# Narrowing attention score products to the array rows of one head

## The chip, the cores and the metric

The kernel runs on all 8 cores of one Trainium2 chip. Each core works on one of eight sequences, and no core needs another. The time is that of the slowest core, in microseconds (us) on the device.

## What is computed

Each sequence has 512 tokens of width 128. The whole is a feed-forward block, an attention layer with a gated feed-forward of its own, and the first block again:

```
x = x + 0.5 * ffn(layernorm(x))
x = x + attn(layernorm(x))
x = x + 0.5 * ffn(layernorm(x))

def attn(x):                                   # 16 heads of 8 features
    h = rms_norm(x) * norm1
    q, k, v = rope(h @ wq.T), rope(h @ wk.T), h @ wv.T
    scores = q @ k.T / sqrt(8), causal
    ctx = softmax(scores) @ v
    y = x + ctx @ wo.T
    h2 = rms_norm(y) * norm2
    return y + (silu(h2 @ w1.T) * (h2 @ w3.T)) @ w2.T
```

The change touches only `scores`, and the row maxima that the softmax needs.

## The kernel before

The 512 tokens are four tiles of 128. The 16 heads are four groups of four, and each head of a group owns a slot of 32 partitions (`SLOT`): high and low parts of q or k, and columns for the row maximum. `qT[:, c]` holds the transposed queries of group c, 128 partitions by 512 queries. `kz[:, 4*c + r]` holds the transposed keys of one head, again 128 partitions by 512 keys, but with zeros outside the slot of head r (`act_k`, `dve_k` write it, one scaled copy for each head). So a product over all 128 partitions gives the scores of one head alone.

Two kinds of product are made from these.

- `pe_max` (L850): queries of one tile as weights, keys as the moving operand, giving queries by keys, only to find each row's maximum. A second product (L852, bf16, the identity times a mask) adds the causal mask. `max_units` cuts a group into 11 units: tile 0 with four heads at once, tile 1 with two heads twice, tiles 2 and 3 with one head four times each. VectorE reduces each (L859) from a ring of three PSUM banks, 2, 3 and 4. When a group's maxima are known, `dve_max_parts` writes them beside the queries, and `pe_mT` transposes again (L823), so that the maximum is subtracted within the product.
- `pe_scores` (L890): keys as weights, queries moving, giving keys by queries. `UNITS` has ten units for a group, each filling one bank: units 0 to 3 are head 0 to 3 with keys 0 (512 columns), units 4 to 7 are a head's keys 1 (384 columns) and keys 3 (128), units 8 and 9 are keys 2 of two heads (256 columns each). ScalarE takes the exponential of each (L901) from banks 5 and 6, in the last group from four banks. GpSimd masks the diagonal blocks (L912).

The context products (`pe_context`, L924) multiply the exponentials by the values: 16 weight columns for each head, written to the 32 partitions of its slot.

TensorE's order is written out by hand. Group 0's 11 maximum units come first, with sets of four transposes between them; then three units of group 1, the transposes of group 0's maxima, and three more units. After this every score unit is followed by one maximum unit of the next groups (`next_max`), the last one of a group by two, until the 44 are used up during group 2. The transposes for the next group's maxima stand ahead of unit 8 (`MT_BEFORE`), the context of the group before stands behind unit 5 (`CONTEXT_AT`), and its transposes behind unit 9. Group 3 has no maxima left to run beside. In group 0 the transposes of qT 3 stand behind unit 1.

Of the kernel before, what the change touches and what calls it, by code (L numbers as in the profile page):

```python
# [27 lines left out]
P = 128  # L28
NCORES, S, D = 8, 512, 128
# [6 lines left out]
HG = 4  # L36
NG = NH // HG
SLOT = P // HG
# [469 lines left out]
def max_units(g):  # L508

    heads = [4, 2, 1, 1]  # L510
    return [(i, r, heads[i]) for i in range(NT) for r in range(0, HG, heads[i])]
# [36 lines left out]
def build(nc, x_in, ffn_w12, ffn_h, ffn_w3, ffn_scales, ffn_s3, attn_qkvo, attn_w13, attn_w2, attn_norms,  # L548
          tables, out):
    with ExitStack() as ctx:  # L550
# [3 lines left out]
        def sb(name, shape, dt):  # L554
            return ctx.enter_context(nc.sbuf_tensor(name, shape, dt))
# [31 lines left out]
        qT = sb("qT", [P, NG, S], F32R)  # L587
# [13 lines left out]
        kz = wide[:, :].rearrange("p (h s) -> p h s", h=NH)  # L601
# [242 lines left out]
        def pe_max(pe, c, unit):  # L844

            i, r0, n = unit
            width = (i + 1) * P
            bank = X.pe_take(pe, (c, unit))
            heads = bank[:, 0:n * width].rearrange("p (h k) -> p h k", h=n)
            pe.matmul(heads, qT[:, c, i * P:(i + 1) * P], kz[:, HG * c + r0:HG * c + r0 + n, 0:width],  # L850
                      start=True, stop=False)
            pe.matmul(heads[:, :, i * P:width], ident16[:, :], mask16[:, :].unsqueeze(1).to_broadcast([P, n, P]),  # L852
                      start=False, stop=True).then_inc(X.filled, 1)
# [20 lines left out]
        def score_bank(n):  # L874
            banks = LAST_SCORE_BANKS if n >= NU * (NG - 1) else SCORE_BANKS
            return banks[n % len(banks)]

        def pe_scores(pe, c, u):
            n = NU * c + u
            bank = score_bank(n)  # L880
            before = max((m for m in range(n) if score_bank(m) == bank), default=None)
            if before is not None:
                pe.wait_ge(exps, before + 1)
            elif c == NG - 1:
                X.wait_read(pe, (c, max_units(c)[-1]))
            if u == 0:
                M.wait_read(pe, ("mT", c))
            bank = psum[:, bank, :]
            for r, j, col in UNITS[u]:
                last = pe.matmul(bank[:, col:col + S - j * P if j != 3 else S], kz[:, HG * c + r, j * P:(j + 1) * P],  # L890
                                 qT[:, c, j * P:S], start=True, stop=True)
            last.then_inc(scores, 1)

        def act_exp(act, c, u):
# [121 lines left out]
        with nc.Block() as block:  # L1016
# [243 lines left out]
            def _(pe):  # L1260
# [51 lines left out]
                for n, unit in enumerate(max_units(0)):  # L1312
                    pe_max(pe, 0, unit)
                    if n in later:
                        pe_columns(pe, [later[n]])
# [3 lines left out]
                def next_max(n):  # L1319
                    for c, unit in islice(ahead, n):  # L1320
                        if unit == max_units(c)[0]:
                            M.wait_read(pe, ("qT", c))
                        pe_max(pe, c, unit)
# [4 lines left out]
                for c in range(NG):  # L1328
                    for u in range(NU):
                        if u == MT_BEFORE and c + 1 < NG:  # L1330
                            pe_mT(pe, c + 1)
                        pe_scores(pe, c, u)
                        if c == 0 and u == 1:
                            pe_columns(pe, [("qT", 3)])
                        if c > 0 and u == CONTEXT_AT:
                            pe_group_context(pe, c - 1)
                        if 0 < c < NG - 1 and u == CONTEXT_READ_AT + 2:
                            pe_ctxT(pe, c - 1)
                        next_max(2 if u == NU - 1 else 1)
# [91 lines left out]
```

## Time and profile before

| | us |
|---|---|
| median of 3 runs | 149.18 (148.95 to 149.3) |
| the profiled execution, own time | 149.17 |
| its span, slowest core (core 1) | 147.3 |
| spans of all cores | 145.5 to 147.3 |
| PE, ACT, DVE busy | 129.9, 88.4, 81.5 |
| maximum products L850, 44 | 18.0 busy |
| score products L890, 64 | 17.9 busy |
| reductions L859, 44 | 25.7 busy |
| exponentials L901, 40 | 22.2 busy |

PE is TensorE's matmuls, PEld its weight loads, DVE VectorE, ACT ScalarE. Matmuls overlap in their pipeline and their ends are modelled, so the distance from one start to the next says more than the duration of one. A timeline row gives start, duration, engine, line, operation, result and operands, shape, how many instructions are merged, and in brackets the idle time before. The share by engine of the chain that ended last tells which engine's work sets the end.

### The profile page before, as it was taken

Reading aid. Unit: us, or ns where it says so; the run is one execution under the profiler, and the core shown is the slowest. Engines: PE = TensorE matmul, PEld = TensorE weight load, DVE = VectorE, ACT = ScalarE, POOL = GpSimd, SP = SyncE. Lnnn points to the kernel's source line nnn. Section 1 sums busy time; section 2 is a strip of 40 time slices with the busy share of each in tenths; the row PEclk is TensorE's granted clock in tenths of the full one; section 3 lists DMA queues with packets and bytes.
Section 4 is the critical chain, followed back from the end, with each engine's and each line's share of the span. In section 5 each row is a group of like instructions: output and inputs, shape, how many; then the busy total and the mean of one; then the engine's idle time right before and its main releaser. Section 6 shows DMA issues by size and latency. Waiting matters only on the chain.

```text
span 147.3 us, 3260 instructions; the slowest of 8 cores (145.5 to 147.3 us)
## 1 busy us (share of the span) xinstructions
PE 129.9 (88%) x920; PEld 97.4 (66%) x920; DVE 81.5 (55%) x207; ACT 88.4 (60%) x196; POOL 35.6 (24%) x66
## 2 busy tenths in 40 slices
PE   4696799999888799999999999697699987999992
PEld 1264498899744465567557565445399755999992
DVE  1629567554488479989848911023564767453011
ACT  4034699652466599488728759673352258997520
POOL 6316640000445900013305114230300123300000
PEclk9999999999999999999999999999999999999999
DMA  4767204530100000000000000000000000000002
GB/s 104 173 220 206 85 7 99 117 105 12 64 0 2 0 4 2 0 0 0 2 4 0 0 4 0 0 4 0 2 0 4 0 0 7 0 4 4 4 0 71
DMA packets 2612, 4.84 MB, mean 33 GB/s; under 512 B 672, under 2 KB 1056, under 8 KB 2592
## 3 DMA queue, kind: packets, MB, share of 16 engines
q1 hardware_dynamic: 2448, 4.56, 11.4%
q8 instruction: 13, 0.21, 0.6%
q14 instruction: 7, 0.06, 0.1%
q10 hardware_dynamic: 144, 0.01, 0.1%
HBM read 4.30 MB, written 0.26 MB: 31 GB/s over the span
## 4 chain that ended last, share of the span: by engine, by line
PE 75%; issue 7%; DVE 7%; ACT 6%; DMA 2%; POOL 1%; DVEq 0%; ACTq 0%; POOLq 0%
PE psum L413 19%; PE psum L890 9%; PE psum L447 8%; PE psum L850 7%; PE psum L924 6%; PE psum L311 5%; PE psum L302 4%; PE psum L823 4%; PE psum L852 2%; ACT wide L835 2%; DMA x<-in_x 2%; PE psum L327 2%; PE psum L766 2%; PE psum L722 1%; PE psum L251 1%
## 5 line engine op out<-in xcount | busy, mean ns | idle before, releaser
L413 PE MATMUL psum<-wide,h 128*128 128x256 f32 x256 | 32.0, 285 | 0.8 <-issue 0.5
L413 PEld LDWEIGHTS psum<-wide,h 128*128 128x128 f32 x256 | 31.0, 192 | 1.6 <-issue 1.6
L859 DVE TENSOR_REDUCE neg_max<-psum 128x1 f32<-128x384 f32 (+3 forms) x44 | 25.7, 637 | 4.8 <-PE psum L852 4.3
L901 ACT ACTIVATE place<-psum 128x512 f32<-128x512 f32 x40 | 22.2, 616 | 9.8 <-PE psum L890 9.5
L850 PE MATMUL psum<-wide,qT 128*128 128x512 f32 (+1 forms) x44 | 18.0, 427 | 0.7 <-ACT qT L829 0.4
L912 POOL TENSOR_SCALAR_AFFINE_SELECT place<-place 128x512 f32<-128x512 f32 x16 | 10.0, 635 | 35.6 <-ACT place L901 35.6
L890 PE MATMUL psum<-qT,wide 128*128 128x384 f32 (+2 forms) x64 | 17.9, 356 | 0.5 <-ACT place L901 0.2
L722 PE MATMUL psum<-zero 128*128 128x512 bf16 x44 | 13.0, 421 | 2.0 <-DVE ones L1155 2.0
L183 POOL TENSOR_TENSOR ln_factor<-ln_base,exponent 128x2 f32<-128x2 f32 x8 | 5.6, 694 | 32.2 <-DVE ln_base L163 31.9
L437 ACT ACTIVATE hy<-psum,scales 128x256 f32<-128x256 f32 x16 | 7.6, 476 | 9.2 <-PE psum L413 8.9
L890 PEld LDWEIGHTS psum<-qT,wide 128*128 128x128 f32 x64 | 10.3, 192 | 3.4 <-issue 3.1
L852 PE MATMUL psum<-mask,ident 128*128 128x128 bf16 (+2 forms) x44 | 11.2, 254 | 0.0
L924 PE MATMUL psum<-place,V 128*16 128x256 f32 (+3 forms) x144 | 9.8, 404 | 1.1 <-ACT ctxs L941 1.1
L455 DVE TENSOR_TENSOR x<-x,psum 128x256 f32<-128x256 f32 x6 | 2.5, 421 | 14.3 <-PE psum L447 14.3
L311 PE MATMUL psum<-place,raw_w 128*128 128x256 f32 x32 | 8.0, 388 | 2.5 <-DVE hf L357 2.2
L850 PEld LDWEIGHTS psum<-wide,qT 128*128 128x128 f32 x44 | 8.3, 189 | 2.7 <-issue 2.5
L430 DVE TENSOR_TENSOR wide<-g,wide 128x256 fp32r<-128x256 f32 x16 | 6.7, 424 | 5.9 <-ACT g L424 5.9
L835 ACT ACTIVATE wide<-psum,tables 128x512 fp32r<-128x512 f32 x14 | 8.6, 714 | 1.7 <-PE psum L823 1.7
L335 ACT ACTIVATE g<-psum,scales 128x256 f32<-128x256 f32 x16 | 7.3, 466 | 3.6 <-PE psum L311 2.1
L380 POOL TENSOR_TENSOR wide<-hf,wide 128x256 fp32r<-128x256 f32 x10 | 7.1, 729 | 9.2 <-ACT wide L341 9.2
L357 DVE SCALAR_TENSOR_TENSOR hf<-psum,scales,g 128x256 f32<-128x256 f32 x16 | 7.5, 480 | 2.9 <-ACT g L335 2.2
L852 PEld LDWEIGHTS psum<-mask,ident 128*128 128x128 bf16 x44 | 4.2, 96 | 7.0 <-issue 5.4
(112 smaller groups left out, 206.8 us busy)
## 6 DMA issues: line engine op xcount, KB each, us to landing
raw_h<-in_ffn_h SPq DMA_DIRECT2D x4, 512.0 KB, 5.6
raw_w<-in_ffn_w SPq DMA_DIRECT2D x2, 256.0 KB, 4.0
place<-in_attn_w SPq DMA_DIRECT2D x2, 256.0 KB, 4.0
x<-in_x SPq DMA_DIRECT2D x1, 256.0 KB, 3.0
w<-in_ffn_w SPq DMA_DIRECT2D x1, 256.0 KB, 2.7
wa<-in_attn_qkvo SPq DMA_DIRECT2D x1, 256.0 KB, 3.6
iw<-in_attn_w SPq DMA_DIRECT2D x1, 256.0 KB, 2.6
out_x<-x SPq DMA_DIRECT2D x2, 128.0 KB, 1.7
```

The costliest lines, as they stand in the source:

```text
L311: pe.matmul(bank, w[:, c * P:(c + 1) * P], self.b.xTw[:, j], start=True, stop=True).then_inc(self.ring.filled, 1)
L413: last = pe.matmul(bank, w[:, k, cols], self.b.H[:, j, src, k, dp], start=(k == 0 and dp == HI), stop=(k == KC - 1 and dp == LO))
L447: last = pe.matmul(bank[:, i * P:(i + 1) * P], self.b.hy[:, j, k, i * P:(i + 1) * P], w[:, k, :], start=(k == 0 and i == 0), stop=(k == KC ...
L722: pe.matmul(psum[:, bank, :], zeros.to_broadcast([P, P]), zeros.to_broadcast([P, S]), start=True, stop=True)
L835: last = act.activation(kz[:, HG * c + r], M.bank(("kT", c)), ACT.Copy, scale=rows[:, r:r + 1])
L850: pe.matmul(heads, qT[:, c, i * P:(i + 1) * P], kz[:, HG * c + r0:HG * c + r0 + n, 0:width], start=True, stop=False)
L852: pe.matmul(heads[:, :, i * P:width], ident16[:, :], mask16[:, :].unsqueeze(1).to_broadcast([P, n, P]), start=False, stop=True).then_inc(X ...
L859: v.tensor_reduce(neg_max[:, c % 2, i, r0:r0 + n], seen, AX_X, ALU.max, negate=True).then_inc(X.read["dve"], 1)
L890: last = pe.matmul(bank[:, col:col + S - j * P if j != 3 else S], kz[:, HG * c + r, j * P:(j + 1) * P], qT[:, c, j * P:S], start=True, sto ...
L901: act.activation(PT[:, c % 2, u], psum[:, score_bank(n), :], ACT.Exp, scale=SCALE).then_inc(exps, 1)
L912: g.affine_select(out=view, in_=view, compare_op=ALU.is_ge, fill=0.0, base=0, pattern=[[0, HG], [1, P]], channel_multiplier=-1).then_inc(m ...
L924: last = pe.matmul(psum[SLOT * r:SLOT * r + NV, bank, first:past], V[:, j, HG * c + r, :], PT[:, c % 2, u, at + first:at + past], start=(j ...
```

## The change

Where a product concerns one head, its operands are cut to the 32 partitions of that head's slot; for two heads (query tile 1) to their 64. The partitions left out hold zeros in `kz`. The products with keys 2 keep all 128 partitions, since two heads share a bank there. Mask products are unchanged, and so is the order.

```diff
@@ pe_max
             heads = bank[:, 0:n * width].rearrange("p (h k) -> p h k", h=n)
-            pe.matmul(heads, qT[:, c, i * P:(i + 1) * P], kz[:, HG * c + r0:HG * c + r0 + n, 0:width],
+            slots = slice(SLOT * r0, SLOT * (r0 + n))
+            pe.matmul(heads, qT[slots, c, i * P:(i + 1) * P], kz[slots, HG * c + r0:HG * c + r0 + n, 0:width],
                       start=True, stop=False)
@@ pe_scores
             for r, j, col in UNITS[u]:
-                last = pe.matmul(bank[:, col:col + S - j * P if j != 3 else S], kz[:, HG * c + r, j * P:(j + 1) * P],
-                                 qT[:, c, j * P:S], start=True, stop=True)
+                slot = slice(SLOT * r, SLOT * (r + 1)) if j != 2 else slice(0, P)
+                last = pe.matmul(bank[:, col:col + S - j * P if j != 3 else S], kz[slot, HG * c + r, j * P:(j + 1) * P],
+                                 qT[slot, c, j * P:S], start=True, stop=True)
```

## Rows read from the trace of the kernel before

**Rows 1.** The page, chain that ended last: shares of the span by engine.

```profile
PE 75%; issue 7%; DVE 7%; ACT 6%; DMA 2%; POOL 1%; DVEq 0%; ACTq 0%; POOLq 0%
```

**Rows 2.** Busy time by stretch, core 1: bounds, length, engines (instructions), clock, DMA.

```profile
61.80:73.50 11.70, 11.35 (x66) 7.74 (x65) 10.29 (x21) 9.17 (x17) 2.99 (x5) 1.00 0.00 1
```

**Rows 3.** Timeline of PE, one round of score, maximum and mask products.

```profile
63.35 0.47 PE L890 MATMUL psum<-qT,wide 128*128 128x512 f32 x1
...
63.67 0.40 PE L850 MATMUL psum<-wide,qT 128*128 128x512 f32 x1
...
63.90 0.23 PE L852 MATMUL psum<-mask,ident 128*128 128x128 bf16 x1
...
63.95 0.47 PE L890 MATMUL psum<-qT,wide 128*128 128x512 f32 x1
```

**Rows 4.** Timeline of the weight loads, the same round.

```profile
63.91 0.20 PEld L890 LDWEIGHTS psum<-qT,wide 128*128 128x128 f32 x1
64.03 0.19 PEld L850 LDWEIGHTS psum<-wide,qT 128*128 128x128 f32 x1
```

**Rows 5.** Timeline of DVE, two unbroken runs of reductions.

```profile
52.61 6.36 DVE L859 TENSOR_REDUCE neg_max<-psum 128x4 f32<-128x512 f32 x11 [1.29 <-PE psum L852]
...
66.78 6.32 DVE L859 TENSOR_REDUCE neg_max<-psum 128x4 f32<-128x512 f32 x10
```

**Rows 6.** Timeline of ACT, an unbroken run of exponentials.

```profile
88.41 4.06 ACT L901 ACTIVATE place<-psum 128x512 f32<-128x512 f32 x8
```

**Rows 7.** Timeline of PE, from the score products into the context of group 0.

```profile
73.17 0.48 PE L890 MATMUL psum<-qT,wide 128*128 128x384 f32 x2
73.57 2.35 PE L924 MATMUL psum<-place,V 128*16 128x512 f32 x32
```

**Rows 8.** Timeline of the weight loads, out of that context.

```profile
75.85 0.19 PEld L850 LDWEIGHTS psum<-wide,qT 128*128 128x128 f32 x1 [0.42 <-issue]
76.19 0.10 PEld L852 LDWEIGHTS psum<-mask,ident 128*128 128x128 bf16 x1 [0.15 <-issue]
```

**Rows 9.** Timeline of PE and its loads, into the flag products.

```profile
22.05 0.52 PE L413 MATMUL psum<-wide,h 128*128 128x256 f32 x3
...
22.50 0.14 PEld L698 LDWEIGHTS psum<-inexact,ones 128*1 128x1 f32 x4
```

**Rows 10.** Timeline of PE ahead of the first score product.

```profile
51.80 0.47 PE L850 MATMUL psum<-wide,qT 128*128 128x512 f32 x1 [0.35 <-ACT qT L829]
...
53.05 0.60 PE L823 MATMUL psum<-ident,kx 128*128 128x128 f32 x4
53.45 0.41 PE L850 MATMUL psum<-wide,qT 128*128 128x384 f32 x1
...
57.03 0.47 PE L850 MATMUL psum<-wide,qT 128*128 128x512 f32 x1
...
57.38 0.48 PE L850 MATMUL psum<-wide,qT 128*128 128x512 f32 x1
...
61.79 0.48 PE L890 MATMUL psum<-qT,wide 128*128 128x512 f32 x1
```

**Rows 11.** Timeline of PE, first and last of seven longer steps.

```profile
64.50 0.23 PE L852 MATMUL psum<-mask,ident 128*128 128x128 bf16 x1
64.67 0.47 PE L890 MATMUL psum<-qT,wide 128*128 128x384 f32 x2
...
82.39 0.23 PE L852 MATMUL psum<-mask,ident 128*128 128x128 bf16 x1
82.56 0.41 PE L890 MATMUL psum<-qT,wide 128*128 128x384 f32 x1
```

**Rows 12.** Core 4 by stretch, then PE timelines of core 4 and core 1.

```profile
9.00:10.00 1.00, 1.00 (x3) 0.67 (x3) 0.00 (x0) 0.47 (x1) 0.00 (x0) 0.50 1.05 389
...
10.47 1.83 PE L311 MATMUL psum<-place,raw_w 128*128 128x256 f32 x4
...
9.19 1.89 PE L311 MATMUL psum<-place,raw_w 128*128 128x256 f32 x8
```

## The prediction

> **What bounds the kernel now.** I read the page's chain of waits first. TensorE carries 75% of it [rows 1], so the question is what its queue does in the stretch that the change touches. That stretch runs from 51.8 us (first maximum product) to about 94.5 us (last score product). The table by stretch shows, for 61.8 to 73.5 us, PE busy 11.35 of 11.70 us, DVE 10.29, ACT 9.17, at a granted clock of 1.00 [rows 2]. All three are nearly full, so a lighter TensorE would soon meet VectorE, while a heavier one has nothing to hide behind.
>
> The timeline of PE shows the pattern: a score product (L890), a maximum product (L850), a mask product (L852), and again. From L890 at 63.35 to L890 at 63.95 is 0.60 us: 0.32, 0.23 and 0.05 [rows 3]. The loads beside it show how this stays dense: while L890 streams from 63.95 on, L850's weights are already being loaded at 64.03; L890's own load begins at 63.91, with the mask product still running [rows 4]. A load takes longer than the mask product, so some 0.1 us of it is bare even now (0.32 for L890 against 0.23 for L850, both 512 columns).
>
> VectorE reads the maxima at the same pace: 11 reductions in 6.36 us from 52.61 on and 10 in 6.32 us from 66.78 on, 0.58 and 0.63 us each, with no gap [rows 5]. ScalarE's exponentials run at 0.51 us each where nothing holds them, 8 in 4.06 us [rows 6].
>
> **What the change does, part by part.** No instruction is added or removed and no semaphore moves. The contraction of 88 products is cut: the 32 maximum products of query tiles 2 and 3 and the 48 score products with keys 0, 1 and 3 go from 128 rows to 32, and the diff gives the 8 maximum products of query tile 1 the 64 rows of their two heads. Mask products, transposes, tile 0's maxima and the score products with keys 2 keep 128. A product streams as many columns as before, so fewer rows save nothing by themselves.
>
> Two things can change: how the array is divided, and what may run beside what.
>
> *The price of a change of division.* The trace has such changes for columns, none for rows. Context products use 16 columns. Before them L890 x2 starts at 73.17; its second part, 128 columns, starts 0.25 later and streams 0.05, so it is through at 73.48, yet the context's first load and product wait until 73.57 [rows 7]: 0.10 us with the array empty, and no load pulled ahead. Leaving the context, the load stands at 75.85 and the mask product behind that maximum product at 76.19: 0.34 us, where the same product with a preloaded weight takes 0.23 [rows 8, 3]: 0.10 us of bare load. The flag products (one column) show it again: three L413 from 22.05, the third starting at 22.29 and streaming 0.12, are through at 22.41, and the next load begins at 22.50 [rows 9]. So I price a division change at 0.10 empty plus the bare part of the next load, 0.10, less what is bare today:
> - into a 32-row product behind a mask product: the load begins at the mask's start + 0.15 instead of at once: **0.15**
> - into a 32-row product behind a long one, or from a 32-row product to a full-array fp32 one: 0.10 + 0.10 = **0.20** (0.15 where today's load is partly bare)
> - from a 32-row product to a mask product (its load is short and not pulled ahead today either): **0.08**
>
> For the row division the bounds are zero (only columns matter) and this price. I take the price, because both column cases, in different stages, agree within 0.01 us and the instruction stream is of the same kind.
>
> The Trainium skill, TensorEngine Tiling (Array Packing), section Tiling Modes, says that changing the mode, not merely the tile, drains TensorE. By that rule the row changes cost as the column ones do; the trace agrees for columns (0.10 us).
>
> *What may overlap.* The context products show that tiles of one division run side by side: a group's 32 instructions stream 10,240 columns, which in turn, at 0.23 us per 512, would take 4.6 us at least, and are through in 2.35 [rows 7]. In the change a score product of head u is followed by a maximum product of another head (units 0 to 4 of each group), in another bank and on other rows. There the second stream may run beside the first. Bounds: 0 (in turn) and 0.23 us (all of it). I take 0.10: the two loads, over 0.1 us each, still follow each other, so the second stream starts a load later than the first. In unit 4, whose score product is in two parts, 0.05.
>
> *The front, 51.8 to 61.8 us*: 17 maximum products before the first score product. 15 of them get 0.15 + 0.08 = 0.23 us more: 3.45 us. The work that is there now [rows 10]: two triples of tiles 0 and 1 at 53.05 - 51.80 = 1.25, four of tile 3 at 57.38 - 57.03 = 0.35, seven of tile 2 at 128 columns less, 0.30, four sets of transposes at 53.45 - 53.05 = 0.40: 2.5 + 1.4 + 2.1 + 1.6 = 7.6 of the 9.99 us up to 61.79. So 2.4 us are waits for VectorE to free a bank; they take up 2.4 of the 3.45. Left: **+1.05** (0 to 3.45). The cover is then gone: 0.30 + 0.23 and 0.35 + 0.23 equal VectorE's 0.58.
>
> *The loop.* Group 0: units 0, 2, 3, 4 one 0.23 each = 0.92; unit 1 has transposes (qT 3) between its two products: 0.15 + 0.18 + 0.13 + 0.08 = 0.54; unit 5 (full maximum of tile 0) 0.15 + 0.15 = 0.30; units 6 and 7, 32 rows then 64 rows then mask, 0.15 + 0.16 + 0.08 = 0.39 each; unit 8, full score product, 0.28; unit 9, two maxima, 0.28 + 0.23 = 0.51. Together 3.33. Group 1: 5 x 0.23 = 1.15; unit 5 only 0.15, as the context behind it changes the division today; units 6 to 9 1.57: together 2.87. Group 2: 1.15, then 0.15 and, into the transposes ahead of unit 8, 0.15: 1.45. Group 3 has no maxima and runs at ScalarE's pace: 0. Sum **+7.65**.
>
> Off that: overlap, 11 x 0.10 + 3 x 0.05 = **-1.25** (0 to -2.83). And TensorE's present waits for exponentials in this loop, which a slower TensorE no longer has: seven gaps in excess of the usual step, from the one behind 64.50 (0.17, where 0.05 is usual) to the one behind 82.39 (0.17) [rows 11], together **-1.46**.
>
> Sum: 1.05 + 7.65 - 1.25 - 1.46 = +6.0 us on the profiled execution's own time of 149.17 us (span 147.3; the rest lies around it), which is also the median within 0.01: **155.2 us**. With the overlap whole: 153.6; with none: 156.4; the front's waits not all used: up to 157.5. This case's own range: 153.2 to 157.5.
>
> **Rivals.**
> *A, faster.* Row divisions change without draining, and streams of different heads run side by side. Then units 0 to 4 lose up to 0.23 of 0.60 us. But VectorE needs 0.58 to 0.63 per maximum, the ring has three banks, and VectorE has only some 1 us of gaps outside the context products between 52.6 and 84 us: the gain ends at about 1 us: 148.2 (147.3 to 148.8). For it: the context's concurrency [rows 7]. Against: the drains around it. The Trainium skill, TensorE: Matmul & The Clock Gate, Part 3, reports 3.07 times the speed for four 32-row products of 512 columns; by that the streams would overlap here almost wholly, but they would still be cut by a full-array mask product after each maximum.
> *B, no effect.* The narrower products run in turn like the wide ones and changes are free: no path changes, 149.2.
> *C, partial.* A row change costs only the lost pull-ahead, or only the empty array: half my price. Then the front's 1.7 us hides in its waits, and the loop gives 3.8 - 1.25 - 1.46 = +1.1: 150.3 (149.3 to 153.2).
>
> Between the forecast and A one number decides, what a row change costs: the front is free up to 2.4 of 3.45, and the loop's charge of 7.65 meets 2.71 of relief at 35% of my price, about 0.07 us for a full change instead of 0.20. Below that it is faster.
>
> **How the numbers follow.** Forecast 0.64, A 0.14, B 0.06, C 0.09, D 0.07. Faster by over 0.2% (0.3 us, about what a measurement of this kernel can tell): A, 0.14, and 0.01 of C: 0.15. Within 0.2%: B and 0.02 of C, 0.08. Slower: the forecast, D and 0.06 of C, 0.77. The range 149.1 to 158.0 leaves out A and D, 0.2.
>
> **What would show it.** In the timeline of PE, a gap of about 0.1 us between the end of a mask product's stream and the next load of L890 or L850, and the weights' load starting with its product instead of ahead of it; L850's start after L890 falling from 0.32 to about 0.2 if streams overlap. A pair at 0.7 us instead of 0.60. The front 1 us longer, VectorE's reductions with gaps, the first context load at about 77 instead of 73.57 us; from 94.5 us on nothing but the shift. Wrong if the pair stays at or under 0.60 (A, B), or if the granted clock leaves 1.00 (D).

## The result and the profile after

The changed kernel takes 170.92 us (170.46 to 171.5, 4 runs) against 149.24 beside it: 1.146 times the time, 95% interval 1.1436 to 1.1483. The forecast was 155.2 us, the range 149.1 to 158.0. The sign was right, the size was not: 21.7 us lost instead of 6.0. Times here and below are medians of runs in the chip's fast state; where fewer than three runs are in it, no interval is given.

The page of the changed kernel, slowest core (core 6): span, busy time, granted clock in 40 slices, the chain's shares by engine.

```profile
span 168.7 us, 3260 instructions; the slowest of 8 cores (163.3 to 168.7 us)
...
PE 154.2 (91%) x920; PEld 103.8 (62%) x920; DVE 84.0 (50%) x207; ACT 89.2 (53%) x196; POOL 35.6 (21%) x66
...
PEclk9999999999999655555555985899999999999999
...
PE 78%; issue 6%; ACT 6%; DVE 5%; DMA 2%; POOL 1%; DVEq 0%; ACTq 0%; POOLq 0%
```

The row to see is PEclk. Before, it was 9 in every slice. Now it drops from the 14th slice on. By stretch on the same core (columns as in [rows 2]; the last but two is the clock):

```profile
51.00:54.00 3.00, 3.00 (x16) 1.73 (x16) 2.65 (x5) 3.00 (x7) 0.00 (x0) 1.00 0.02 5
54.00:60.00 6.00, 6.00 (x20) 2.97 (x18) 3.94 (x7) 3.94 (x8) 0.00 (x0) 0.64 0.00 1
60.00:85.00 25.00, 25.00 (x73) 12.62 (x72) 13.06 (x24) 8.81 (x16) 2.50 (x4) 0.50 0.00 0
...
98.00:108.00 10.00, 9.92 (x59) 4.35 (x59) 5.38 (x11) 3.63 (x7) 1.14 (x2) 0.66 0.01 2
...
112.00:168.00 56.00, 49.15 (x406) 40.33 (x404) 22.52 (x65) 30.84 (x77) 8.49 (x14) 1.00 0.02 7
```

While the narrow maxima of the front ran, TensorE's granted clock went from 1.00 to 0.50, that is from 2.4 to 1.2 GHz. It stayed there through the loop, in which PE is busy all the time and VectorE only half (13.06 of 25.00). It came back at 92.4 us, as group 0's context block ended. It fell again at about 100 us, in the next run of narrow pairs. It came back for good at about 107 us, near the end of group 1's context block; no maxima are left behind that. Core 5 shows the same: back at about 87 and 102 us, each time near the end of a context block.

The cores differ in when this happened, and so two clocks can be read in one execution. The mean clock and span of two cores:

```profile
core 5: 163.3 us, clock 0.904
core 6: 168.7 us, clock 0.867
```

Core 5 still had 1.00 at 62 us. Its timeline of PE in the front and at the first pair, and its loads there:

```profile
50.29 0.47 PE L851 MATMUL psum<-wide,qT 128*128 128x512 f32 x1 [0.36 <-ACT qT L829]
...
52.11 0.60 PE L823 MATMUL psum<-ident,kx 128*128 128x128 f32 x4
...
55.62 0.23 PE L853 MATMUL psum<-mask,ident 128*128 128x128 bf16 x1
55.78 0.49 PE L851 MATMUL psum<-wide,qT 32*128 32x512 f32 x1
56.20 0.23 PE L853 MATMUL psum<-mask,ident 128*128 128x128 bf16 x1
...
61.83 0.23 PE L853 MATMUL psum<-mask,ident 128*128 128x128 bf16 x1
61.99 0.49 PE L892 MATMUL psum<-qT,wide 32*128 32x512 f32 x1
61.99 0.44 PE L851 MATMUL psum<-wide,qT 32*128 32x384 f32 x1
62.41 0.23 PE L853 MATMUL psum<-mask,ident 128*128 128x128 bf16 x1
```

```profile
61.99 0.18 PEld L892 LDWEIGHTS psum<-qT,wide 32*128 32x128 f32 x1
61.99 0.18 PEld L851 LDWEIGHTS psum<-wide,qT 32*128 32x128 f32 x1
```

A maximum unit of tile 3 takes 56.20 - 55.62 = 0.58 us, where [rows 10] has 0.35: the 0.23 of the prediction. The next load begins 0.16 after the start of the mask product (61.83 to 61.99), at the time of its product. A pair of score and maximum takes 0.58 from mask to mask: both products start at 61.99, loads and all. So at full clock the pair is no slower than the 0.60 of [rows 3], where the prediction expected 0.7 and had named 0.60 or less as a sign against itself. The front takes 61.99 - 50.29 = 11.70 us, against 9.99 before.

The same pair on core 6 at 0.50:

```profile
69.55 0.79 PE L892 MATMUL psum<-qT,wide 32*128 32x512 f32 x1
69.55 0.79 PE L851 MATMUL psum<-wide,qT 32*128 32x512 f32 x1
70.27 0.29 PE L853 MATMUL psum<-mask,ident 128*128 128x128 bf16 x1
70.49 0.79 PE L892 MATMUL psum<-qT,wide 32*128 32x512 f32 x1
```

0.94 us instead of 0.58. The wide products pay too: group 0's context block, 2.35 us in [rows 7], takes 4.47:

```profile
87.83 4.47 PE L926 MATMUL psum<-place,V 128*16 128x512 f32 x32
```

How much is clock? Low time, the time at 0.50, is twice the missing part of the mean clock: 31.4 us on core 5, 44.9 on core 6. For 13.5 us more of it core 6 is 5.4 us longer, 0.40 per us. Taken back to none, core 5's 163.3 becomes about 151 us. Against 147.3 before, that is some 4 us for changes of division less overlap, and some 18 us for the clock. This is an estimate from two cores. All eight cores in all four runs agree with it: a straight line through these 32 spans, over their low time, rises by 0.41 us per us and reaches 151.2 us (give or take 1.5) where the low time is none. The mean span of the cores before is 146.7.

### The profile page after: what moved, and what is told of

Its sections match the earlier page's. It is cut to its first block, busy times and chain, and to the rows that moved or that the text cites. A ratio compares the mean times of both kernels' runs of the same rounds, so it can differ in the third digit from the quotient of the medians.

```text
span 168.7 us, 3260 instructions; the slowest of 8 cores (163.3 to 168.7 us)
## 1 busy us (share of the span) xinstructions
PE 154.2 (91%) x920; PEld 103.8 (62%) x920; DVE 84.0 (50%) x207; ACT 89.2 (53%) x196; POOL 35.6 (21%) x66
## 4 chain that ended last, share of the span: by engine, by line
PE 78%; issue 6%; ACT 6%; DVE 5%; DMA 2%; POOL 1%; DVEq 0%; ACTq 0%; POOLq 0%
PE psum L413 15%; PE psum L892 12%; PE psum L851 10%; PE psum L926 8%; PE psum L447 7%; PE psum L853 6%; PE psum L823 4%; PE psum L302 4%; PE psum L311 3%; DMA x<-in_x 2%; PE psum L722 2%; PE psum L327 1%; PE psum L766 1%; PE psum L251 1%; PE psum L955 1%
## 5 line engine op out<-in xcount | busy, mean ns | idle before, releaser
L860 DVE TENSOR_REDUCE neg_max<-psum 128x1 f32<-128x384 f32 (+3 forms) x44 | 28.1, 643 | 23.2 <-PE psum L853 23.1
L903 ACT ACTIVATE place<-psum 128x512 f32<-128x512 f32 x40 | 22.8, 614 | 26.6 <-PE psum L892 26.5
L851 PE MATMUL psum<-wide,qT 32*128 32x384 f32 (+3 forms) x44 | 28.8, 655 | 0.4 <-ACT qT L829 0.4
L892 PE MATMUL psum<-qT,wide 32*128 32x384 f32 (+3 forms) x64 | 23.3, 458 | 0.4 <-ACT place L903 0.2
L892 PEld LDWEIGHTS psum<-qT,wide 32*128 32x128 f32 (+1 forms) x64 | 12.2, 238 | 6.0 <-issue 3.9
L722 PE MATMUL psum<-zero 128*128 128x512 bf16 x44 | 13.9, 443 | 2.0 <-DVE ones L1157 2.0
L851 PEld LDWEIGHTS psum<-wide,qT 32*128 32x128 f32 (+2 forms) x44 | 10.9, 247 | 6.5 <-issue 5.2
L926 PE MATMUL psum<-place,V 128*16 128x256 f32 (+3 forms) x144 | 13.6, 528 | 1.3 <-ACT ctxs L943 1.3
L853 PE MATMUL psum<-mask,ident 128*128 128x128 bf16 (+2 forms) x44 | 13.6, 309 | 0.0
L853 PEld LDWEIGHTS psum<-mask,ident 128*128 128x128 bf16 x44 | 4.5, 103 | 14.4 <-issue 14.4
L926 PEld LDWEIGHTS psum<-place,V 128*16 128x16 f32 x144 | 4.3, 115 | 8.5 <-issue 7.9
L972 DVE RECIPROCAL recip<-psum 128x16 f32<-128x16 f32 (+1 forms) x5 | 1.2, 238 | 15.6 <-PE psum L955 13.6
```

What stands on the lines that cost most here:

```text
L722: pe.matmul(psum[:, bank, :], zeros.to_broadcast([P, P]), zeros.to_broadcast([P, S]), start=True, stop=True)
L851: pe.matmul(heads, qT[slots, c, i * P:(i + 1) * P], kz[slots, HG * c + r0:HG * c + r0 + n, 0:width], start=True, stop=False)
L860: v.tensor_reduce(neg_max[:, c % 2, i, r0:r0 + n], seen, AX_X, ALU.max, negate=True).then_inc(X.read["dve"], 1)
L903: act.activation(PT[:, c % 2, u], psum[:, score_bank(n), :], ACT.Exp, scale=SCALE).then_inc(exps, 1)
L926: last = pe.matmul(psum[SLOT * r:SLOT * r + NV, bank, first:past], V[:, j, HG * c + r, :], PT[:, c % 2, u, at + first:at + past], start=(j ...
```

## The experiments

The question was why the clock fell. Two theories. **Rows**: products on 32 rows leave most of the array unused. **Empty**: the array stands empty at each change of division, and the rows don't matter. They don't exclude each other. All ratios are to the kernel before on the same chip.

**wide_mask_columns**: changes of division without any narrow contraction.

```diff
# pe_max, from the kernel before
-            pe.matmul(heads[:, :, i * P:width], ident16[:, :], mask16...to_broadcast([P, n, P]),
-                      start=False, stop=True).then_inc(X.filled, 1)
+            for m in range(0, P, SLOT):
+                part = bank[m:m + SLOT, 0:n * width].rearrange("p (h k) -> p h k", h=n)
+                last = pe.matmul(part[:, :, i * P:width], ident16[:, m:m + SLOT],
+                                 mask16...to_broadcast([P, n, P]), start=False, stop=True)
+            last.then_inc(X.filled, 1)
```

> Score and maximum products keep all 128 rows; each mask product is made of four column tiles of 32 columns, so the array changes its division twice for each of the 44 maximum units, and stands empty at each change, with no 32-row product anywhere. Price by the rows of before and by the changed kernel at full clock (0.23 us for a unit): front 17 x 0.23 - 2.4 of waits = 1.5, loop 27 x 0.23 - 1.46 = 4.8, together +6.3: about 155.5 us. Theory Rows (the clock falls because 32-row products leave most of the array unused): clock 1.00 throughout, 155.5 us. Theory Empty (it falls because the array stands empty at each change): clock at 0.50 for some 30 us or more, 165 us or more.

156.29 us, ratio 1.0449 (1.0428 to 1.0469). Timeline of PE and the loop's stretch:

```profile
65.78 0.50 PE L893 MATMUL psum<-qT,wide 128*128 128x512 f32 x1
66.11 0.40 PE L850 MATMUL psum<-wide,qT 128*128 128x512 f32 x1
66.44 0.24 PE L854 MATMUL psum<-mask,ident 128*32 128x128 bf16 x4
66.61 0.50 PE L893 MATMUL psum<-qT,wide 128*128 128x512 f32 x1
```

```profile
60.00:84.00 24.00, 24.00 (x204) 13.55 (x203) 17.30 (x32) 13.89 (x26) 3.55 (x6) 1.00 0.01 2
```

The pair is 0.83 us, 0.23 over before, the clock 1.00. No core in any of the four runs has a mean clock under 0.989, which the kernel before has too. So the price of two changes is right for columns and rows alike, and with all rows at work the changes alone don't bring the clock down. Empty is out as the sole cause.

**rows64**: every narrowed product on the 64 rows of its pair of heads.

```diff
-            slots = slice(SLOT * r0, SLOT * (r0 + n))
+            slots = slice(2 * SLOT * (r0 // 2), 2 * SLOT * (r0 // 2) + max(2, n) * SLOT)
-                slot = slice(SLOT * r, SLOT * (r + 1)) if j != 2 else slice(0, P)
+                slot = slice(2 * SLOT * (r // 2), 2 * SLOT * (r // 2 + 1)) if j != 2 else slice(0, P)
```

> As the changed kernel, but every narrowed product uses the 64 rows of its pair of heads instead of 32. Changes of division are as many and in the same places; two heads of the same pair can no longer run side by side. Theory Rows: twice the rows at work, so the clock falls later, for less time or not at all; 154 to 162 us. Theory Empty: the empty times are the same, so the clock record is the same as with 32 rows, and the time at least 171 us.

167.56 us, ratio 1.1178 (1.1097 to 1.1258). Cores of one execution:

```profile
core 4: 165.4 us, clock 0.897
core 5: 154.6 us, clock 0.989
```

Both numbers missed: the slowest core is beyond what Rows gave. But three cores kept 0.977 or more (1, 5 and 7), with the same changes in the same places; with 32 rows no core in any run is above 0.916. Between cores 4 and 5 there are 10.8 us for 30.7 us of low time (34.1 and 3.4), 0.35 per us, near the 0.40 above.

**maxima_only** and **scores_only**: each half of the diff alone.

> Only the maximum products are narrowed, the score products keep 128 rows. At full clock: front as in the changed kernel (+1.1), in the loop each narrow maximum costs 0.20 into it and 0.08 out of it: 25 x 0.28 = 7.0 less 1.46 of waits, +6.6: 155.8 us. Theory Rows: full-array score products take turns with narrow maxima in the loop, so the clock falls in the front at most and comes back in the loop: 156 to 162 us. Theory Empty: more changes of division in the loop than in the changed kernel (no pair shares one), clock down as long or longer: 172 us or more.

> Only the score products with keys 0, 1 and 3 are narrowed, the maxima keep 128 rows. The front (before the first score product) must be as in the kernel before. At full clock the loop has 21 narrow score units beside maxima, each 0.15 in and 0.20 out: +7.3 less 1.46, and about +0.3 in group 3: about 155.3 us. Theory Rows: full-array maxima in the loop hold the clock up, it can fall only in groups 2 and 3 where no maxima are left: 155 to 160 us. Theory Empty: clock falls in the loop as in the changed kernel: 165 us or more.

maxima_only takes 172.86 us, scores_only 160.2 (two runs each). The first is as slow as the whole change: 40 narrow products with no partner, and full score products in turn with them didn't hold the clock as Rows had it; the number is the one Empty gave. Its low time is no longer than that of the whole change (41 us on its slowest core, core 6, against 44.9). A line through its spans over low time, as above, is at 153.7 us where the low time is none, against the changed kernel's 151.2. A stretch of maxima_only, core 6:

```profile
70.00:80.00 10.00, 10.00 (x29) 5.80 (x28) 5.22 (x9) 4.17 (x8) 1.87 (x3) 0.50 0.00 0
```

scores_only has its front at full clock and falls only later (on core 0 from 66 us on), in shorter pieces (core clocks 0.945 to 0.978 in the execution with a profile), at the 160 of Rows. But it falls already beside the full maxima, where Rows had it only in groups 2 and 3. So Rows in its simple form falls short: narrow products bring the clock down even when wide ones stand between them.

**narrow_no_mask** and **wide_no_mask**: the 44 mask products left out, in the changed kernel and in the one before.

```diff
             pe.matmul(heads, qT[...], kz[...],
-                      start=True, stop=False)
-            pe.matmul(heads[:, :, i * P:width], ident16[:, :], mask16...to_broadcast([P, n, P]),
-                      start=False, stop=True).then_inc(X.filled, 1)
+                      start=True, stop=True).then_inc(X.filled, 1)
```

> The changed kernel without the mask products of the maxima: each maximum is then over all keys of the query's tile, also later ones, which softmax's result does not depend on. Between a score product and a maximum product of tiles 2 and 3, both on 32 rows, no change of division is left; changes stay only at transposes, tiles 0 and 1, keys 2 and the contexts. Theory Rows: the clock falls all the same, as early as in the changed kernel or earlier, since the only 128-row products between the narrow ones are gone; the pair is then paced by VectorE at 0.6 us even at 0.50 of the clock, contexts and transposes take double: 155 to 162 us. Theory Empty (empty array at changes draws the clock down): hardly any changes left, clock near 1.00, 147 to 149 us.

> The kernel before without the mask products of the maxima (each maximum is over all keys of the query's tile). Both theories: clock 1.00. 28 products of 0.05 us and 12 of 0.1 to 0.2 us go, with their 0.02 of load; in the front VectorE sets the pace, in the loop TensorE shares it with VectorE, so about 1 us of the 1.5 to 2 us in the loop shows: 148.2 us, the kernel that could beat both.

narrow_no_mask takes 159.57 us, ratio 1.0666 (1.0623 to 1.0708). Core 7, a stretch and the timeline of PE:

```profile
60.00:80.00 20.00, 19.31 (x64) 11.12 (x68) 13.85 (x27) 10.96 (x20) 3.13 (x5) 0.50 0.00 0
```

```profile
64.87 0.79 PE L851 MATMUL psum<-wide,qT 32*128 32x512 f32 x1
64.87 0.79 PE L890 MATMUL psum<-qT,wide 32*128 32x512 f32 x1
64.88 0.79 PE L851 MATMUL psum<-wide,qT 32*128 32x512 f32 x1
64.88 0.79 PE L890 MATMUL psum<-qT,wide 32*128 32x512 f32 x1
```

Four narrow products start within 0.01 us, with no change between them, and the clock is 0.50 all the same. Few changes are left in this stretch, at transposes and full products. So a change beside every unit is not needed for the fall. This and wide_mask_columns are the two ends: narrow rows with few changes bring it, changes without narrow rows don't. By the order in the code the four products belong to four heads, so for that moment all 128 rows are at work, and the clock stays at 0.50.

wide_no_mask takes 147.74 us, ratio 0.9895 (0.9854 to 0.9937): faster than both kernels, by 1%. In the execution with a profile all eight cores have clock 1.000. (The mask products of 0.05 us are 32, not the 28 of the expectation. That a larger maximum changes nothing holds in exact arithmetic; a row whose later keys score far higher could lose precision.) The change's own idea, run against this better base, is pairs_no_mask below.

**narrow_zeros** and **wide_zeros**: more work, all rows.

```diff
# pe_max, ahead of the mask product
+            zeros = zero16[:, 0:1]
+            pe.matmul(bank[:, 0:n * width], zeros.to_broadcast([P, P]), zeros.to_broadcast([P, n * width]), start=False,
+                      stop=False)
```

> The changed kernel with one more product ahead of each mask product: zeros on all 128 rows, as many columns as the maximum product (384 or 512), added to the same bank, so the result stays. It adds no change of division, only work of 0.16 to 0.21 us on the whole array. At full clock: the changed kernel's 153.6 to 155.2 plus 44 x 0.2 = 8.9, about 163 us. Theory Rows: the whole-array work holds the clock up for most or all of the stage, 162 to 166 us, which is less than the changed kernel's 171 although it does more. Theory Empty: same empty times, clock down again, 180 us or more.

> The kernel before with the same zero products, as the control for the run with narrow products: clock 1.00. Front 17 x 0.2 - 2.4 of waits = +1.0, loop 27 x 0.21 - 1.46 = +4.2: about 154.4 us under both theories.

narrow_zeros takes 165.07 us, ratio 1.1017 (1.095 to 1.1085), so with 44 products added to the changed kernel it is 5.9 us faster than that kernel. Core 2, timeline of PE and a stretch:

```profile
67.63 0.50 PE L895 MATMUL psum<-qT,wide 32*128 32x512 f32 x1
67.63 0.50 PE L851 MATMUL psum<-wide,qT 32*128 32x512 f32 x1
68.07 0.39 PE L854 MATMUL psum<-zero 128*128 128x512 bf16 x1
68.30 0.22 PE L856 MATMUL psum<-mask,ident 128*128 128x128 bf16 x1
68.44 0.49 PE L895 MATMUL psum<-qT,wide 32*128 32x512 f32 x1
```

```profile
60.00:70.00 10.00, 9.84 (x48) 4.39 (x47) 7.28 (x14) 4.42 (x8) 0.23 (x1) 1.00 0.00 0
```

A pair is 0.81 us, 0.58 and the zeros' 0.22, less than the 0.94 without them at half clock. The same changes, the same narrow products, and a clock of 1.00. The slowest core (core 3, 163.1 us) shows where the zeros' reach ends, in its row of 40 slices:

```profile
PEclk9999999999999999999999999786999999999999
```

It falls only in slices 26 to 28, from 102 to 114 us. That is group 3, whose narrow score products have no maxima, and so no zeros, beside them. Ahead of it, from 50 to 102 us, the clock is 1.00 on all eight cores of this execution, through all 44 units.

The control, wide_zeros, takes 155.90 us (1.0446, 1.0401 to 1.0491), 1.5 over its expectation. Its span on core 1 is 152.5 us against 147.3 before, +5.2 as expected (1.0 + 4.2), and its front there is 11.2 us, +1.2. The excess lies outside the span: the runs of wide_zeros last 2.9 to 4.6 us longer than their slowest core's span, those of narrow_zeros 2.0 to 3.4, and those of every kernel without the zeros 1.8 to 1.9. What that time is, the traces don't show.

**pairs** and **pairs_same_head**: narrow only where score and maximum units stand side by side; in the second the order of heads is turned, so that both use the same rows.

```diff
# pairs, from the changed kernel
-            slots = slice(SLOT * r0, SLOT * (r0 + n))
+            narrow = c > 0 and max_units(c).index(unit) >= 6
+            slots = slice(SLOT * r0, SLOT * (r0 + n)) if narrow else slice(0, P)
-                slot = slice(SLOT * r, SLOT * (r + 1)) if j != 2 else slice(0, P)
+                slot = slice(SLOT * r, SLOT * (r + 1)) if u < 5 and c < NG - 1 else slice(0, P)
# pairs_same_head, besides
-    return [(i, r, heads[i]) for i in range(NT) for r in range(0, HG, heads[i])]
+    units = [(i, r, heads[i]) for i in range(2) for r in range(0, HG, heads[i])]
+    return units + [(i, (r + 1) % HG, 1) for i in range(2, NT) for r in range(HG)]
```

> Narrow only where a score product and a maximum product of different heads stand side by side: score units 0 to 4 of groups 0 to 2 and the maximum unit behind each. Everything else keeps 128 rows. At full clock each of 13 pairs pays 0.15 + 0.08 and gets back up to 0.23 by overlap; unit 1 of group 0, with transposes inside, pays 0.54 and gets nothing. Full overlap: +0.5 us, 149.9; no overlap: 152.9. Theory Rows: the clock may dip for some us where five pairs follow each other, up to 153.

> As pairs, but the order of the heads in tiles 2 and 3 is turned by one, so that each narrow maximum product has the same head, and so the same 32 rows, as the score product ahead of it. Only the overlap goes. If overlap needs different rows and gives 0.23 us in each of 13 pairs: 3.0 us slower than pairs, about 152.9 us. If the loads or the bank decide instead: the same as pairs.

pairs takes 155.67 us (three runs, 154.61 to 156.57) and pairs_same_head 158.2 (two runs, 157.35 and 159.0), against 149.01 before; over all eight runs of each the medians are 156.47 and 160.54. The clock was low for longer in the second, so the difference doesn't give the worth of the overlap. At clock 1.00 the timeline separates the two. pairs_same_head, core 4:

```profile
72.85 0.49 PE L894 MATMUL psum<-qT,wide 32*128 32x512 f32 x1
73.18 0.39 PE L853 MATMUL psum<-wide,qT 32*128 32x512 f32 x1
73.50 0.23 PE L855 MATMUL psum<-mask,ident 128*128 128x128 bf16 x1
73.66 0.49 PE L894 MATMUL psum<-qT,wide 32*128 32x512 f32 x1
```

0.33 from score to maximum and 0.81 for the pair, against 0.00 and 0.58 with different heads: overlap needs different rows, and is worth up to 0.23 us. There it cancels the two changes' 0.23 and no more. Not every pair gets all of it. pairs, core 0:

```profile
72.62 0.46 PE L893 MATMUL psum<-qT,wide 32*128 32x512 f32 x1
72.74 0.47 PE L852 MATMUL psum<-wide,qT 32*128 32x512 f32 x1
```

Here the second product starts 0.12 behind the first. The spans of all cores in all eight runs give the mean: a line through them over low time, as above, is at 147.2 us for pairs and 149.1 for pairs_same_head where the low time is none (each give or take 0.5), against a mean of 146.4 before on that chip. So at full clock pairs loses 0.8 us, and the overlap is worth 1.9 us in its 14 pairs (15 less the one with transposes; the expectations count 13), some 0.14 each. The time of pairs missed its 153: its execution with a profile has spans of 149.2 us (core 6, clock 0.977) to 152.8 (core 5, 0.955), and the slowest core sets the time.

**pairs_no_mask**: pairs without the mask products.

> As pairs, without the mask products of the maxima, to be read against the wide kernel without them (147.7). Between five pairs in a row no change of division is left, and each can overlap: TensorE would need under 0.5 us for a pair, less than VectorE's 0.6, so VectorE sets the pace: 147.3 to 148.0 if the clock holds. Theory Rows: with no 128-row product inside a run of five pairs (3 us) the clock dips, 148 to 152 us.

153.92 us, ratio 1.032 (1.0294 to 1.0346). Two cores:

```profile
core 4: 145.3 us, clock 1.000
...
core 7: 152.4 us, clock 0.944
```

The core that kept its clock has the 145.3 us that core 4 of wide_no_mask has. With changes gone and overlap there nothing is won. VectorE's first 11 reductions take 6.28 us on the one and 6.27 on the other, without a gap: it sets the pace there. Where the clock falls, 7 us are lost.

**front_only**: narrow in the 17 units ahead of the first score product alone.

```diff
-            narrow = c > 0 and max_units(c).index(unit) >= 6
+            narrow = c == 0 or c == 1 and max_units(c).index(unit) < 6
-                slot = slice(SLOT * r, SLOT * (r + 1)) if u < 5 and c < NG - 1 else slice(0, P)
+                slot = slice(0, P)
```

> Narrow only in the 17 maximum units ahead of the first score product (15 of them have fewer rows), all later ones wide. At full clock +1.05: 150.3 us. Theory Rows: the clock falls in or just behind the front, near 48 to 58 us, for a few us, and comes back once the wide loop runs: 151 to 156 us. Theory Empty is out by the run with mask products in column tiles; it would give the same here.

156.07 us, ratio 1.049 (1.0467 to 1.0513). Two cores:

```profile
core 2: 148.2 us, clock 1.000
...
core 6: 153.5 us, clock 0.956
```

Core 2 at full clock is 1.5 us over the same core before (146.7); the working gave 1.05. Its front takes 11.60 us (51.10 to 62.70), 1.6 more than before. The rest, up to 5 us more on other cores, is clock. On core 6 it falls just before 60 us, with no narrow score product yet, and comes back near 68 us, while the wide loop runs. (Some 3 us of this core's low time lie before 12 us and have nothing to do with the change.)

## Why the prediction was wrong

- **What bounds the kernel**: right for the loop. TensorE set the end, VectorE close behind, and a heavier TensorE had nothing to hide behind: VectorE's waits for L853 grew to 23.1 us and ScalarE's for L892 to 26.5.
- **The price of a change of division**: right. 0.23 us for a unit, so 0.58 and 0.53 us for units of tiles 3 and 2 at full clock, 0.83 for the pair of wide_mask_columns. The Trainium skill's rule on draining (TensorEngine Tiling (Array Packing), Tiling Modes) holds for rows as for columns here.
- **The overlap**: mechanism right, size off. The term was 0.10 us a pair. In pairs whose products start together it is 0.23, the upper bound, as the two loads run at once (both at 61.99) and don't follow each other as I had argued. In other pairs the second product does start 0.12 later, and the mean in pairs is some 0.14. So the term should have been 1.9 us or a little more, not 1.25.
- **The front**: +1.05 forecast, 1.7 measured on core 5 (11.70 us against 9.99). With the 7.6 us of work that the prediction counts, that is 4.1 us added, not 3.45. The first triple shows one part: 52.11 - 50.29 = 1.82 us instead of 1.25, 0.57 more where two narrowed products were priced at 0.46. This miss of 0.65 and that of the overlap cancel by luck: the sum stays at +6.0, and the line through the changed kernel's cores gives +4.5, give or take 1.5, at full clock.
- **The clock**: this step failed. The forecast took it as 1.00 throughout; rival D, with 0.07, was what happened. The time lies in D's 158 to 175, but its price of some 10 us, from a third of the stage, was too small: the slowest core had 44.9 us of low time and lost some 18. The evidence I set against D was no evidence. I read the context products as a light load since each has 16 columns, yet each works on all 128 rows, and they run side by side. No stretch of the trace before had a quarter of the rows alone at work, so it could not speak for the clock at 1.00; an unknown of that kind should have held the range open upward.
- **Rival A** was half there: streams of different heads overlap, in some pairs fully, but the changes cost as much, and without the changes VectorE allows no gain (pairs_no_mask, core 4).

What stays open: Rows alone doesn't give maxima_only its 172.86 us, and Empty alone gives neither wide_mask_columns nor narrow_no_mask. In this stage the clock fell only in kernels with narrow rows, in every one of them. How they and the empty time add up, whether it is the rows or the amount of work in the array that counts (the zeros add both), and why cores with the same program fall at different times, no run here settles.

## What to carry to other kernels

Cutting a contraction to fewer rows made no product shorter here. What it can give is products on different rows side by side. By these runs that could pay only with nothing of another division between them, where the engine that reads them can take more, and if the clock holds; no run here reached that. Where the rows at work are cut, read the granted clock by stretch and by core before anything else: a loss here is multiplied into the wide products of the stage too (the context block's 2.35 us became 4.47).

## What the runs showed of the hardware

- More work made a kernel faster: 44 products of zeros on all rows held the clock at 1.00 on all eight cores for as long as they ran, and took the changed kernel from 170.9 to 165.1 us.
- Cores of one execution, with the same program, differ in mean granted clock from 1.000 to 0.955 (front_only), and by 5 us in span with it.
- In the runs of the changed kernel and its variants a core's span grows by 0.36 to 0.45 us for each us of low time, not by the 0.5 that TensorE's own work, twice as long, would give.
- Narrow products are recorded out of program order. In the code both parts of a score unit (384 and 128 columns, one head) stand ahead of the maximum product of another head. On core 6 of the changed kernel the maximum starts between them:

```profile
71.43 0.69 PE L892 MATMUL psum<-qT,wide 32*128 32x384 f32 x1
71.44 0.79 PE L851 MATMUL psum<-wide,qT 32*128 32x512 f32 x1
71.92 0.30 PE L892 MATMUL psum<-qT,wide 32*128 32x128 f32 x1
```
